# A two-layer audio tower on eight cores: which early loads stand in front of the first work, who issues the shift rows, and the durations by which the work is ordered

## The chip, the cores and the metric

The kernel runs on the 8 cores of one Trainium2 chip. Each core computes one of 8 samples, and no core exchanges anything with another. Time is device microseconds of the slowest core. The kernel before took 335.65 us, the median of three runs (333.68 to 337.61). The profiled execution took 333.63 us; its slowest core, core 0, has a span of 331.9 us.

## The reference, cut to what matters

For each sample (128 channels by 750 time steps, fp32) the reference computes:

```python
fwd = ewma(x);  bwd = ewma(x reversed) reversed          # carry = 0.1*x + 0.9*carry, first value x[0]
h = ((fwd + bwd) * 0.5).T @ W.T + b                      # 750 tokens of 256
h = h + attention0(layernorm(h))                         # 16 heads of 16, causal, softmax, Wo
h = h + experts(layernorm(h))                            # 8 experts, one chosen by argmax of logits
h = h + attention1(layernorm(h))                         # the same with rotary positions
h = h + int8_product(layernorm(h), rhs)                  # rows and columns scaled by their maxima / 127
```

The softmax of both layers is taken as it stands: a row's maximum is subtracted before the exponential. Everything is computed in fp32, or in sums of two or three bf16 parts that amount to it.

## The kernel before, in words

**Tiling.** The 750 tokens are six blocks of 125, and the blocks form three parts p = 0, 1, 2 of 250 tokens. Projections (`tok`, `xt`, `qk`, `v`, `ao`, `wo`, `logit`, `mask`, `w1`, `w2`, `qktok`) run block by block or part by part. A step is a tuple such as `("qk", layer, w, p)`, with w = 0 for queries and 1 for keys.

**Start.** SyncE (SP) issues all twelve loads in one go, L579. VectorE (DVE) runs `scan` (L1026 to L1037: scale x, two running sums, add them), then `b2` (L1044 to L1056: splits the experts' second bias into bf16 parts; it reads `misc`), then `tok` (L1065), which adds the bias to the products of TensorE (PE) and writes `res`. GpSimd (POOL) fills constants, the longest being `kp` (L973), then copies the identity (L976), the mask (L980) and, from `misc`, the pick matrices (L982).

**Queries and keys.** Each is split into three bf16 parts: high (ScalarE, ACT, L858), the rest (DVE, L1093), mid (ACT), low (DVE, L1104). SP writes the three together to DRAM (`out`, L584), waits until they have landed, and reads them back as six strips laid out by heads (`strips`, L593), so that one matmul with 96 rows gives the fp32 score.

**Maxima, then shift, then scores.** The search for row maxima goes in rounds. A round is a part and a range of heads: part 0 in one round of 16 heads, part 1 in two of 8, part 2 in four of 4, so 7 a layer. In a round, PE forms the scores (`max`, L693, with the mask added at L697), DVE takes the maxima (L1120, L1123) and splits them in three (L1138 to L1145), PE transposes them (`shift`, L706), ACT copies them out (`mt`, L858), and a DMA of SP (L598) puts them as three more rows under the queries. Only then may the scores proper of these heads run on PE (L721), whose rows now hold the shift; ACT takes the exponential (L909), POOL clears the diagonal (L1008), PE multiplies by the values (L739).

**Order.** Nothing is ordered by hand. `program()` simulates the five engines with the durations of the table `WORK`, one DMA time, a hop between engines and weights in `FIRST`, and picks at each moment the step with the longest way behind it; each engine then executes its own list in that order and waits by semaphores. Two rings of PSUM banks serve maxima (3 banks) and products (2), two more banks serve the scores. `FROM` gives the earliest time of steps that wait for loads.

Of the kernel before, what the change touches and what calls it, by code (L numbers as in the profile page):

```python
# [27 lines left out]
TB = 125  # L28
# [18 lines left out]
NSTRIP = len(Q_PARTS)  # L47
KROWS = NSTRIP * DH
# [3 lines left out]
ROUNDS = [(0, 0, H)] + [(1, h, H // 2) for h in (0, H // 2)] + [(2, h, GH) for h in range(0, H, GH)]  # L52
# [51 lines left out]

def score_steps(layer, p, g, k):

    return [("scores", layer, p, g, k, half) for half in range(GH * queries_of(p, k) // 500)]
# [7 lines left out]
def max_work(layer, r, u):  # L115
# [7 lines left out]
    "scan": [("DVE", 4.3)], "prepare": [("POOL", 2.5)], "b2": [("DVE", 3.6)],  # L123
    "bias1": [("PE", 0.4), ("DVE", 0.1), ("POOL", 2.0)],
    "rhs": [("DVE", 4.8)], "rhsturn": [("PE", 0.3), ("ACT", 0.5)], "rhsscale": [("PE", 0.3), ("ACT", 0.3)],
    "tok": [("PE", 1.0), ("DVE", 0.6)], "stats": [("DVE", 0.95), ("POOL", 1.35)], "apply": [("ACT", 1.0)],
    "xt": [("PE", 0.5), ("ACT", 0.5)],
    "qk": lambda layer, w, p: [("PE", (1.85, 0.5)[layer]), ("ACT", 0.5), ("DVE", 0.6)],
    "mid": [("ACT", 0.55)], "low": [("DVE", 0.6)], "out": [("SP", 0.47)],
    "strips": [("SP", 0.47 * NSTRIP)],  # L130
    "v": [("PE", 0.95), ("ACT", 0.3)], "max": max_work, "shift": [("PE", 0.1), ("ACT", 0.2), ("SP", 0.47)],
    "scores": score_work, "values": lambda layer, p, g, k: [("PE", queries_of(p, k) / 600 + 0.08)], "sums": [("ACT", 0.3)],
    "turn": [("PE", 0.48), ("DVE", 0.6)], "ao": [("PE", 0.5), ("ACT", 0.5)], "wo": [("PE", 0.95), ("DVE", 0.35)],
    "logit": [("PE", 0.15), ("DVE", 1.2)], "mask": [("PE", 0.1), ("ACT", 0.3)], "w1": [("PE", 2.1), ("ACT", 1.2)],
    "w2": [("PE", 2.0), ("DVE", 0.35)], "qktok": [("PE", 1.85), ("DVE", 1.9)], "quant": [("DVE", 2.6)],
    "qt": [("PE", 0.1), ("ACT", 0.45)], "ffn": [("PE", 0.3), ("DVE", 0.6)], "store": [("DVE", 0.6), ("SP", 0.47)],
}
LINE = 1.0
HOP = 0.2
DMA = 2.0  # L140

FIRST = {"shift": 100, ("scores", 0): 20, ("stats", 4): 30, ("values", 1): 10, ("max", 0): 10, "w1": -10,
         "stats": 20, "store": 5, "low": 20, ("turn", 0): 20, ("v", 0): -10}
# [13 lines left out]
def all_steps():  # L157
# [11 lines left out]
    def queries_keys(layer, p, *needs):  # L169
# [5 lines left out]
        for w in range(2):  # L175
            add(("out", layer, w, p), ("low", layer, w, p))
            add(("strips", layer, w, p), ("out", layer, w, p))
# [1153 lines left out]
```

## Time and profile before

| | |
|---|---|
| median of three runs | 335.65 us (333.68 to 337.61) |
| profiled execution | 333.63 us |
| its span, slowest core (fastest core) | 331.9 us (322.4 us) |
| busy share of the span: PE, DVE, ACT, POOL | 78%, 63%, 51%, 19% |
| bytes moved | 20.13 MB |

All times below are microseconds from the start of core 0's span unless another core is named. The busy figures are sums over a stretch; a matmul counts twice where it is fp32, since it then has two records.

### The profile page before, as it was taken

To read this page: it belongs to the slowest core of one execution; us is meant where nothing else is said; L and a number is where in the kernel's file an instruction comes from. 1 tells how busy PE (TensorE), PEld (TensorE's weight loads), DVE (VectorE), ACT (ScalarE), POOL (GpSimd) and SP (SyncE) were. 2 spreads that over 40 slices of the span, in tenths; PEclk is the share of its full clock that TensorE was granted. 3 is DMA by queue.
4 is the path that set the end of the run, shared out by engine and by line. 5 is a ranking of instruction groups with operands and counts; after the bars stand their busy time and mean duration, and the time that the engine had idled before them with its cause. 6 is when DMAs were issued, how large, how long until landed. Compare 5 with 4: busy or idle time off the path is not lost. (4 is left out here: it accounts for less than half of the span.)

```text
span 331.9 us, 5930 instructions; the slowest of 8 cores (322.4 to 331.9 us)
## 1 busy us (share of the span) xinstructions
PE 259.2 (78%) x2146; PEld 181.1 (55%) x2146; DVE 208.5 (63%) x640; ACT 170.3 (51%) x318; POOL 61.6 (19%) x132
## 2 busy tenths in 40 slices
PE   0405886819899999999997779799969999889711
PEld 0304765607666587675664558666637666454400
DVE  5535353836787786778256775569947899990141
ACT  9404451105585788855574262537545756755210
POOL 9014000203322313120020110313111312101010
PEclk9965897976999999999999989879998999995875
DMA  6960176852000000000014327000450000002001
GB/s 148 246 189 20 50 185 184 233 136 55 3 2 3 3 0 3 3 1 4 0 48 139 95 93 183 7 2 1 139 146 0 3 3 0 4 3 61 1 0 31
DMA packets 15208, 20.13 MB, mean 61 GB/s; under 512 B 2147, under 2 KB 12366, under 8 KB 15179
## 3 DMA queue, kind: packets, MB, share of 16 engines
q1 hardware_dynamic: 15179, 19.75, 21.6%
q8 instruction: 17, 0.28, 0.4%
q14 instruction: 12, 0.10, 0.1%
HBM read 14.23 MB, written 5.38 MB: 59 GB/s over the span
## 5 line engine op out<-in xcount | busy, mean ns | idle before, releaser
L909 ACT ACTIVATE probs<-st 125x500 f32<-125x500 f32 x168 | 91.9, 586 | 52.8 <-PE st L721 50.3
L1120 DVE CUSTOM_DVE_ANT_0 aside<-bank,causal 125x500 bf16<-125x500 f32 (+1 forms) x128 | 75.0, 609 | 17.8 <-PE bank L693 16.7
L693 PE MATMUL bank<-kp,qp 96*125 96x250 bf16 (+1 forms) x384 | 68.5, 275 | 10.0 <-DMA kp<-spread 9.5
L721 PE MATMUL st<-qp,kp 99*125 99x250 bf16 (+1 forms) x384 | 66.3, 281 | 11.6 <-DMA qp<-mt 8.2
L693 PEld LDWEIGHTS bank<-kp,qp 96*125 96x125 bf16 x384 | 47.0, 145 | 25.2 <-DMA kp<-spread 10.7
L1008 POOL TENSOR_SCALAR_AFFINE_SELECT probs<-probs 125x500 f32<-125x500 f32 x48 | 30.9, 646 | 148.6 <-ACT probs L909 148.3
L721 PEld LDWEIGHTS st<-qp,kp 99*125 99x125 bf16 x384 | 41.9, 146 | 28.5 <-ACT probs L909 11.3
L1123 DVE TENSOR_REDUCE mx<-bank 125x1 f32<-125x250 f32 (+2 forms) x88 | 41.5, 483 | 22.0 <-PE bank L697 12.4
L739 PE MATMUL acc<-probs,va 125*17 125x250 f32 (+1 forms) x768 | 53.5, 371 | 2.1 <-ACT probs L909 1.3
L865 ACT ACTIVATE xn<-res,offset,rstd 125x256 f32<-125x256 f32 x24 | 13.1, 592 | 25.3 <-POOL offset L999 25.2
L739 PEld LDWEIGHTS acc<-probs,va 125*17 125x17 f32 x768 | 15.3, 98 | 18.7 <-issue 9.6
L637 PE MATMUL bank<-w_first,hidden 128*125 128x256 f32 x12 | 5.6, 643 | 21.8 <-DVE hidden L1037 12.5
L1093 DVE TENSOR_TENSOR rest<-bank,parts 128x500 f32<-128x500 f32 x12 | 8.0, 673 | 17.6 <-ACT parts L858 17.6
L858 ACT ACTIVATE os<-acc 128x250 f32<-128x250 f32 x24 | 9.1, 380 | 17.1 <-PE acc L739 17.1
L858 ACT ACTIVATE xt<-bank 128x500 f32<-128x500 f32 (+1 forms) x21 | 12.4, 588 | 8.3 <-PE bank L620 4.4
L858 ACT ACTIVATE va<-bank 125x256 f32<-125x256 f32 x12 | 4.6, 383 | 23.3 <-PE bank L628 23.2
L637 PEld LDWEIGHTS bank<-w_first,hidden 128*125 128x125 f32 x12 | 3.7, 326 | 23.1 <-issue 12.5
L1085 DVE TENSOR_TENSOR res<-bank,res 125x256 f32<-125x256 f32 x18 | 7.6, 422 | 12.6 <-PE bank L628 7.2
L628 PE MATMUL bank<-w_o,xt 128*125 128x256 f32 x48 | 14.2, 427 | 1.3 <-ACT xt L858 0.7
L994 POOL TENSOR_SCALAR veps<-mv 125x2 f32<-125x2 f32 x15 | 3.4, 223 | 63.3 <-DVE mv L1080 63.0
L653 PE MATMUL bank<-xt,w_qvk 128*128 128x250 f32 x48 | 12.8, 427 | 1.8 <-DVE rest L1093 1.8
L786 PE MATMUL bank<-xt,w 128*128 128x250 f32 x48 | 13.5, 413 | 0.0
(128 smaller groups left out, 353.2 us busy)
## 6 DMA issues: line engine op xcount, KB each, us to landing
spread<-parts SPq DMA_DIRECT2D x12, 375.0 KB, 3.8
qp<-spread SPq DMA_DIRECT2D x36, 125.0 KB, 3.0
kp<-spread SPq DMA_DIRECT2D x36, 125.0 KB, 3.0
w<-in_w SPq DMA_DIRECT2D x2, 512.0 KB, 14.4
w_qvk<-in_wqvk SPq DMA_DIRECT2D x1, 768.0 KB, 13.4
w_qkv<-in_wqkv SPq DMA_DIRECT2D x1, 768.0 KB, 16.0
out<-res SPq DMA_DIRECT2D x3, 250.0 KB
w_o<-in_wo SPq DMA_DIRECT2D x2, 256.0 KB, 15.6
```

Source lines behind the costliest of these rows:

```text
L628: last = mm(o[0:TB, 0:D], xt[:, c, t * TB:(t + 1) * TB], weights[:, c], start=(c == 0), stop=(c == KC - 1))
L653: last = mm(o[:, c * TP:(c + 1) * TP], w_qvk[:, k, col:col + 128], xt[:, k, tokens(p)], start=(k == 0), stop=(k == KC - 1))
L693: last = mm(o[0:TB, j * n + k:j * n + k + w], qp[0:KROWS, p, h0 + j, i % BP * TB:(i % BP + 1) * TB], kp[layer][0:KROWS, (k0 + k) // TP, h0 ...
L721: last = mm(st[n % SBANKS][0:TB, j * nq:(j + 1) * nq], kp[layer][:, kb // BP, h, kb % BP * TB:(kb % BP + 1) * TB], qp[:, p, h, TP - nq:TP] ...
L739: last = mm(acc[32 * j:32 * j + DH + 1, a % ABANKS, TP - nq:TP], va[layer][:, kb, g * GH + j, :], probs[:, n % RING, j * nq:(j + 1) * nq], ...
L786: mm(to, w_1[:, k, m * 128:(m + 1) * 128], xt[:, k, tokens(p)], start=(k == 0), stop=False)
L858: return nc.scalar.activation(o, i, ACT.Copy)
L865: last = nc.scalar.activation(dst[:, t, :], src[:, t, :], ACT.Identity, bias=offset[:, t:t + 1], scale=rstd[:, t:t + 1])
L909: nc.scalar.activation(probs[:, chunk % RING, half * 500:(half + 1) * 500], st[n % SBANKS][0:TB, 0:500], ACT.Exp, scale=scale).then_inc(s_ ...
L1008: g.affine_select(out=o, in_=o, compare_op=ALU.is_ge, fill=0.0, base=0, pattern=[[0, GH], [1, TB]], channel_multiplier=-1).then_inc(s_mask ...
L1120: ins = v.tensor_tensor_reduce(masked[:, (layer * NUNITS + FIRST_UNIT[r] + u) % ASIDE, 0:n], o[0:TB, 0:n], causal[:, T - n:T], 1.0, NEG, A ...
L1123: ins = v.tensor_reduce(to, o[0:TB, 0:nh * n].rearrange("p (h t) -> p h t", h=nh), AX.X, ALU.max)
```

## The change

It has seven pieces.

1. **Loads.** Only x, `first`, `b_tok`, `wqvk` and the last 125 columns of the causal mask are loaded at the start; POOL fills the other mask columns with zeros. The other seven loads become a step `loads`, which SP reaches after the strips of layer 0's part 2. `b_tok` is spread over 128 partitions rather than 125. `b2`, `bias1` and the new POOL step `picks` come after `loads`.
2. **Scan.** x is no longer scaled beforehand: the first columns are divided by alpha, the two running sums read x itself, PE adds them by two products (12 matmuls instead of 6), and `tok` on DVE scales by alpha / 2.
3. **Part 0's queries and keys** go to DRAM as three DMAs each, one for each bf16 part, as soon as it exists; their strips follow in three groups.
4. **Part 0's maxima** take two rounds of 8 heads, so that there are 8 rounds a layer.
5. **Shift rows** are issued by ACT, right behind its copy.
6. **The ordering model** gets other durations, a queue of DMAs, and other `FIRST` and `FROM` values.
7. **Waits** follow from these (`misc` is awaited at `logit`, the pick matrices at `w1`).

```diff
+PIECES = (((0,), (1,), (2,)), ((0, 1, 2),), ((0, 1, 2),))
-ROUNDS = [(0, 0, H)] + [(1, h, H // 2) for h in (0, H // 2)] + [(2, h, GH) for h in range(0, H, GH)]
+ROUNDS = [(0, h, H // 2) for h in (0, H // 2)] + [(1, h, H // 2) for h in (0, H // 2)] + [(2, h, GH) for h in range(0, H, GH)]
...
-    "scan": [("DVE", 4.3)], "prepare": [("POOL", 2.5)], "b2": [("DVE", 3.6)],
+    "scan": [("DVE", 4.0)], "prepare": [("POOL", 0.7)], "picks": [("POOL", 0.9)], "b2": [("DVE", 2.8)],
...
+    "v": [("PE", 0.96), ("ACT", 0.3)], "max": max_work, "shift": [("PE", 0.15), ("ACT", 0.75)],
...
-FROM = {"scan": 3.7, "prepare": 9.0, "b2": 9.0, "bias1": 30.0, "rhs": 140.0, "w2": 30.0}
+FROM = {"scan": 4.7, "prepare": 10.0, "picks": 80.0, "b2": 80.0, "bias1": 75.0, "rhs": 140.0, "w2": 30.0}
...
+    add(("loads",), *[("strips", 0, w, NP - 1, 0) for w in range(2)])
+    add(("picks",), ("loads",), ("prepare",))
+    add(("b2",), ("loads",))
+    add(("bias1",), ("loads",))
...
+            def part_out(s, layer, w, p, piece):
+
+                q0, q1 = PIECES[p][piece][0], PIECES[p][piece][-1] + 1
+                sp.wait_ge((s_high, s_mid, s_low)[q1 - 1][layer], 2 * p + w + 1)
...
+                sp.dma_start(spread[layer, w, p, :, q0 * KC * TP:q1 * KC * TP],
+                             parts[w][(layer * NP + p) % 2][:, q0:q1].rearrange("p q c t -> p (q c t)"))\
+                    .then_inc(s_spread[layer][w][p][piece], 16)
...
-            def shift(s, layer, r):
-                await_done(sp, s)
-                p, h0, nh = ROUNDS[r]
-                sp.dma_start(qp[KROWS:SROWS, p, h0:h0 + nh, :], mt[0:3 * nh * BP, (layer * NR + r) % 2, :])\
-                    .then_inc(s_mrow[(layer * NR + r) % 2], 16)
...
+                for n, way in enumerate((fwd, bwd)):
+                    if p == 0:
+                        pe.wait_ge(s_scan, n + 1)
+                    for j, t in enumerate(blocks_of(p)):
+                        last = mm(o[0:TB, j * D:(j + 1) * D], way[:, t * TB:(t + 1) * TB], w_tok,
+                                  start=(n == 0 and j == 0), stop=(n == 1), skip_group_check=True)
...
                 consumed(copy(mt[0:3 * m, rr % 2, :], low_view(s)[0:3 * m, 0:TB]), s)
+                await_done(act, s)
+                p, h0, nh = ROUNDS[r]
+                act.dma_start(qp[KROWS:SROWS, p, h0:h0 + nh, :], mt[0:3 * m, rr % 2, :]).then_inc(s_mrow[rr % 2], 16)
...
+                g.memset(causal[:, 0:T - TB], 0.0).then_inc(s_zeros, 1)
...
-                v.tensor_scalar(xs, xin, ALPHA * 0.5, None, ALU.mult)
-                v.tensor_scalar(ends[:], xin[:, 0::T - 1], 0.5, None, ALU.mult).then_inc(s_xs, 1)
-                dve.wait_ge(s_xs, 1)
+                v.tensor_scalar(fwd[:, 0:1], xin[:, 0:1], 1.0 / ALPHA, None, ALU.mult)
+                v.tensor_scalar(bwd[:, T - 1:T], xin[:, T - 1:T], 1.0 / ALPHA, None, ALU.mult).then_inc(s_ends, 1)
```

What it moves on the engines is seen at three places.

DVE near the start of the program. Before, the eight instructions of `b2` (they read `misc`, or what was made of it) stand between the sum of the two directions (`hidden<-hidden`) and the first bias (`res<-bank,b_tok`); in the changed kernel the list begins as the second fence shows:

```order
L1037 TENSOR_TENSOR hidden<-hidden 128x250 x3
L1044 CAST b_2s<-misc 8x256
L1045 CAST hidden<-misc 8x256
L1046 CAST hidden<-misc 8x256
L1048 TENSOR_TENSOR hidden<-misc,hidden 8x256
L1050 TENSOR_TENSOR hidden<-misc,hidden 8x256
L1052 CAST b_2s<-hidden 8x256
L1054 CAST hidden<-hidden 8x256
L1056 TENSOR_TENSOR b_2s<-hidden 8x256
L1065 TENSOR_TENSOR res<-bank,b_tok 125x512 x2
```

```order
L1074 TENSOR_SCALAR hidden<-parts_0 128x1
L1075 TENSOR_SCALAR hidden<-parts_0 128x1
L1078 SCALAR_TENSOR_TENSOR hidden<-decay,hidden,parts_0 128x749
L1079 SCALAR_TENSOR_TENSOR hidden<-decay,hidden,parts_0 128x749
L1108 SCALAR_TENSOR_TENSOR res<-bank,b_tok 125x512
L1120 BN_STATS stats<-res 125x6 x2
L1124 BN_AGGR mv<-stats 125x2 x2
```

The instructions on `misc` and the scaling of x are gone from here; the bias of part 0 stands right behind the sums.

The first shift rows. Before, they are in SP's list behind the six query strips of part 2; in the changed kernel they are in ACT's list behind the copy `mt`:

```order
L593 DMA qp<-spread 16x8x500 x6
L598 DMA qp<-mt 3x32x125
L593 DMA kp<-spread 16x8x500 x6
L598 DMA qp<-mt 3x16x125 x2
L598 DMA qp<-mt 3x8x125 x4
```

```order
L899 ACTIVATE mt<-bank 48x125
L945 DMA qp<-mt 3x16x125
L954 ACTIVATE probs<-st 125x500
L899 ACTIVATE os<-acc 128x2x125
L954 ACTIVATE probs<-st 125x500 x2
```

No transfer of SP stands ahead of a shift any more, and an exponential of ACT stands behind each.

ACT late in layer 0's attention, where the experts' activation (`hidden<-bank,bias`, L932 before, L977 after) falls among the exponentials (`probs<-st`). Before, for the experts of part 1, and then the split of layer 1's first queries and keys (`parts_1`):

```order
L909 ACTIVATE probs<-st 125x500 x2
L932 ACT_TABLE_LOAD
L932 ACTIVATE hidden<-bank,bias 128x250 x4
L909 ACT_TABLE_LOAD
L909 ACTIVATE probs<-st 125x500 x2
L858 ACTIVATE parts_1<-bank 128x500
L858 ACTIVATE parts_1<-rest 128x500
L909 ACTIVATE probs<-st 125x500 x4
```

and after the change, for the experts of parts 0 and 1:

```order
L977 ACT_TABLE_LOAD
L977 ACTIVATE hidden<-bank,bias 128x250 x4
L954 ACT_TABLE_LOAD
L954 ACTIVATE probs<-st 125x500 x4
L977 ACT_TABLE_LOAD
L977 ACTIVATE hidden<-bank,bias 128x250 x2
L954 ACT_TABLE_LOAD
L954 ACTIVATE probs<-st 125x500
L977 ACT_TABLE_LOAD
L977 ACTIVATE hidden<-bank,bias 128x250 x2
L954 ACT_TABLE_LOAD
```

The experts of part 0 stood two groups of heads earlier before; now those of both parts stand in the last group. Nine table loads stand in the whole list instead of seven, and layer 1's `parts_1` now comes only after the last exponential of layer 0.

## Rows read from the trace of the kernel before

**Rows 1.** The page: PE's busy tenths and its granted clock in 40 slices.

```profile
PE   0405886819899999999997779799969999889711
...
PEclk9965897976999999999999989879998999995875
```

**Rows 2.** Busy time by stretch (PE, PEld, DVE, ACT, POOL, clock, DMA share, GB/s).

```profile
0.00:74.70 74.70, 36.26 (x207) 28.56 (x207) 36.20 (x76) 25.59 (x30) 14.48 (x36) 0.83 0.57 155
...
74.70:332.00 257.30, 222.95 (x1939) 152.51 (x1939) 172.27 (x564) 144.71 (x288) 47.08 (x96) 0.92 0.12 33
175.00:215.00 40.00, 31.99 (x216) 24.58 (x209) 25.29 (x68) 17.49 (x34) 4.67 (x13) 0.94 0.39 107
```

**Rows 3.** Timeline, 0 to 45 us: start, duration, engine, line, idle before it.

```profile
2.64 5.10 POOL L973 MEMSET kp<- 3x6000 f32 x1
4.35 3.79 DVE L1026 TENSOR_SCALAR parts<-parts 128x750 f32<-128x750 f32 x1 [2.89 <-DMA parts<-in_x]
...
10.04 1.75 DVE L1031 TENSOR_TENSOR_SCAN hidden<-decay,ends,parts 128x749 f32<-128x749 f32 x1
...
12.50 3.58 PE L637 MATMUL bank<-w_first,hidden 128*125 128x256 f32 x8 [12.50 <-DVE hidden L1037]
...
21.43 0.28 DVE L1044 CAST b_2s<-misc 8x256 bf16<-8x256 f32 x1 [8.42 <-DMA misc<-in_misc]
...
24.65 1.29 DVE L1065 TENSOR_TENSOR res<-bank,b_tok 125x512 f32<-125x512 f32 x2
...
32.29 5.50 PE L653 MATMUL bank<-xt,w_qvk 128*128 128x250 f32 x16
```

**Rows 4.** Two of these DVE instructions on other cores: core 6, then core 2.

```profile
5.01 3.14 DVE L1026 TENSOR_SCALAR parts<-parts 128x750 f32<-128x750 f32 x1 [3.55 <-DMA parts<-in_x]
...
17.34 0.28 DVE L1044 CAST b_2s<-misc 8x256 bf16<-8x256 f32 x1 [4.33 <-DMA misc<-in_misc]
```

**Rows 5.** Timeline, 52 to 75 us: from the first maxima to the first scores.

```profile
52.79 0.27 PE L693 MATMUL bank<-kp,qp 96*125 96x125 bf16 x1 [3.66 <-DMA kp<-spread]
...
53.52 0.68 DVE L1123 TENSOR_REDUCE mx<-bank 125x4 f32<-125x500 f32 x1 [3.62 <-PE bank L697]
...
64.70 0.18 DVE L1138 TENSOR_SCALAR ms<-mx 125x32 bf16<-125x32 f32 x1
...
66.10 1.87 PE L693 MATMUL bank<-kp,qp 96*125 96x250 bf16 x10
...
66.49 0.26 ACT L858 ACTIVATE mt<-bank 96x125 bf16<-96x125 bf16 x1
...
70.68 0.83 SPq L598 DMA_DIRECT2D qp<-mt  x1
...
74.72 1.09 PE L721 MATMUL st<-qp,kp 99*125 99x250 bf16 x4 [6.75 <-DMA qp<-mt]
```

**Rows 6.** DMA issues by line (duration ns min/median/max) and the last shift in the chain.

```profile
L593 SPq DMA_DIRECT2D kp<-spread x36: 555/600/607, 45.9 to 244.4; - x36
...
L598 SPq DMA_DIRECT2D qp<-mt x14: 698/716/833, 70.7 to 296.8; - x14
...
296.78 2.07 DMA qp<-mt
```

**Rows 7.** Between the layers: last and first exponential, a table load, products of `qktok`.

```profile
174.99 0.58 ACT L909 ACTIVATE probs<-st 125x500 f32<-125x500 f32 x1
...
178.93 1.88 PE L805 MATMUL bank<-w_qkv,xt 128*125 128x512 f32 x4
...
211.79 1.28 ACT L909 ACT_TABLE_LOAD   x1 [0.84 <-PE st L721]
213.09 1.07 ACT L909 ACTIVATE probs<-st 125x500 f32<-125x500 f32 x2
```

**Rows 8.** Products of the experts' bias, reductions of part 0's maxima.

```profile
L676 PE MATMUL bank<-misc,w 128*64 128x1 f32 x32 | 1.1, 199 | 0.0
L1123 DVE TENSOR_REDUCE mx<-bank 125x4 f32<-125x500 f32 x8 | 5.3, 675 | 7.0 <-PE bank L697 7.0
```

More of the change, by code:

```diff
@@ L130 @@
[L130 to L134, printed above, removed]
@@ new lines @@
+    "xt": [("PE", 0.45), ("ACT", 0.5)],
+    "qk": lambda layer, w, p: [("PE", (1.7, 0.5)[layer]), ("ACT", 0.5), ("DVE", 0.6)],
+    "mid": [("ACT", 0.55)], "low": [("DVE", 0.6)], "out": [("SP", 0.5)],
+    "strips": lambda layer, w, p, piece: [("SP", ISSUE * len(strips_of(w, p, piece)))], "loads": [("SP", 3.5)],
+    "v": [("PE", 0.96), ("ACT", 0.3)], "max": max_work, "shift": [("PE", 0.15), ("ACT", 0.75)],
+    "scores": score_work, "values": lambda layer, p, g, k: [("PE", 0.69 if queries_of(p, k) == TP else 0.44)],
@@ L140 @@
-DMA = 2.0
+HOP = 0.15
+ISSUE = 0.65
+BEGIN = 1.6
+SHIFT = 1.6
+MOVE = {"out": lambda layer, w, p, piece: 0.65 * len(PIECES[p][piece]), "store": lambda p: 2.0, "loads": lambda: 15.0,
+        "strips": lambda layer, w, p, piece: 0.62 * len(strips_of(w, p, piece))}
 FIRST = {"shift": 100, ("scores", 0): 20, ("stats", 4): 30, ("values", 1): 10, ("max", 0): 10, "w1": -10,
-         "stats": 20, "store": 5, "low": 20, ("turn", 0): 20, ("v", 0): -10}
-FROM = {"scan": 3.7, "prepare": 9.0, "b2": 9.0, "bias1": 30.0, "rhs": 140.0, "w2": 30.0}
+         "stats": 20, "store": 5, "low": 20, ("turn", 0): 20, ("v", 0): -10, "out": 50, "strips": 50}
@@ L175, in queries_keys @@
         for w in range(2):
-            add(("out", layer, w, p), ("low", layer, w, p))
-            add(("strips", layer, w, p), ("out", layer, w, p))
+            for piece, made in enumerate(PIECES[p]):
+                add(("out", layer, w, p, piece), (("qk", "mid", "low")[max(made)], layer, w, p))
+                add(("strips", layer, w, p, piece), ("out", layer, w, p, piece))
         for t in blocks_of(p):
@@ L274, in way_of @@
             behind = [way_of(u) for u in users[s]]
-            way[s] = sum(d + (DMA if e == "SP" else 0) + HOP for e, d in work[s]) + max(behind + [0])
+            way[s] = sum(d + HOP for _, d in work[s]) + moved(s) + max(behind + [0])
             if s in after:
@@ L308, in ready @@
                 return None
+        if s[:2] == ("xt", 2) and not begun["logit", s[2]]:
+            return None
         if s[0] == "scores":
@@ L347, in program @@
         else:
-            ended[s] = at + d + (DMA if e == "SP" else 0)
+            ended[s] = at + d
+            if s[0] == "shift":
+                ended[s] += SHIFT
+            if s[0] in MOVE:
+                ended[s] = queue = max(queue, at + BEGIN + ISSUE) + MOVE[s[0]](*s[1:])
             del waiting[s]
@@ L591, in strips @@
+            def strips(s, layer, w, p, piece):
+                sp.wait_ge(s_spread[layer][w][p][piece], 16)
+                for strip in strips_of(w, p, piece):
+                    q = (Q_PARTS, K_PARTS)[w][strip]
                     to = (qp, kp[layer])[w][strip:KROWS:NSTRIP, p]
@@ L606, in _ @@
             load()
-            walk("SP", {"out": part_out, "strips": strips, "shift": shift, "store": store})
+            walk("SP", {"out": part_out, "strips": strips, "store": store, "loads": loads})
             sp.wait_ge(s_stored, NP * 16)
```

107 lines of the change are left out of this document (55 added, 52 removed).

## The prediction, on record before the run

> **What bounds the kernel now.** I read the page's forty slices first [rows 1]. From the tenth slice on, 75 us into the span, PE is at eight or nine tenths nearly everywhere; before that it is not. So I cut the span where the first scores proper run, at 74.72 [rows 5]. Ahead of the cut PE is busy 36.3 of 74.7 us; behind it, 223.0 of 257.3 with 34.3 idle, ScalarE 144.7 and VectorE 172.3 [rows 2]. Behind the cut PE is the bound; ahead of it a chain of waits is. The timeline gives that chain.
>
> (1) VectorE has its two running sums by 11.8, yet the first bias is added at 24.65: the instructions of `b2` stand in between and the first of them waits 8.42 us for `misc` until 21.43 [rows 3]. PE's first products wait with it. On core 2 `misc` was there at 17.34 [rows 4], so this wait also spreads the cores.
> (2) From that bias to the first product of maxima it takes 28.1 us, 24.65 to 52.79 [rows 3, 5].
> (3) From there to the first scores it takes 21.9 us [rows 5]. All of part 0's maxima come first (to 64.70), then the split and the copy `mt` (to 66.75). SP issues the shift only at 70.68, behind six strips, and it lands 4.0 us later, where 2.07 is seen when the queue is empty [rows 5, 6].
>
> **What the change is worth, piece by piece.** First the new time of the cut.
>
> Start. x lands at 4.35, but the scaling of 750 columns there takes 3.79 us and ends at 8.14, 0.40 after POOL's fill of `kp` ends at 7.74. On core 6 x landed at 5.01 and the instruction ended at 8.15 all the same [rows 3, 4]. So it waited for POOL and then took 0.4. SBUF — State Buffer of the Trainium skill, section Who interferes with whom, says as much: a one-source VectorE instruction in a two-port mode and a GpSimd instruction lock each other out for their whole length; by it the removed scaling of all columns wins nothing if the scaling of one column still waits. The change keeps two one-column scalings ahead of the sums. No row shows one column under a fill. Bounds: they wait like the 750 columns, or they take 0.4 right after 4.35. I take the wait, since the nearest row is the same operation at the same place. POOL also gets 625 more columns to fill first; at the 5.10 us of 6000 columns that is 0.5, so the fill ends at 8.3. Then 0.4 for the scalings, 1.75 for each of the two sums (nothing on them changes) and two products of the second direction at 0.9 each (3.58 for four, [rows 3]): the bias starts at 8.3 + 0.4 + 3.5 + 1.8 + 0.1 = **14.1** rather than 24.65. Without the wait it is 10.1.
>
> Bias to first maxima. Two biases stood ahead of the first statistics, now one: 0.65 less. The high parts leave for DRAM before the low ones exist. But SP still issues twelve strips at 0.60 = 7.2 us behind the last small store, and the two stores of part 1 now stand among them and can make it wait for part 1's low parts. I take 27.0 for 28.1; bounds 24 and 30. `w_qvk` is in time, for only 1.5 MB are loaded early.
>
> First maxima to first scores. 0.7 to the first result; six reductions instead of twelve at 0.68 [rows 8], 4.1; the split, four small instructions, 0.9; transposition and copy 1.2 (before, 64.70 to 66.75 less the split); the shift, no longer behind strips in SP's list, 2.07 to 4.0 [rows 5, 6]; I take 3.1 since SP's strips of part 2 still use the DMA engines. Sum 10.0; bounds 8.5 and 13.
>
> The cut moves to 14.1 + 27.0 + 10.0 = **51.1**, that is 23.6 us earlier.
>
> Now what lies behind it, 257.3 us before.
> - Work that was done ahead of the cut and is not any more: the seven units of part 1's maxima, 2.6 us of PE (1.87 for five, [rows 5]), and the experts' bias, 1.1 [rows 8]. PE is the bound there: **+3.7**. The doubled first products lie ahead of the cut and are in the 14.1.
> - ScalarE issues 16 shifts. One cost SP 0.72 [rows 6]; with the wait for its own copy (0.26, [rows 5]) ScalarE stands still about 0.98 us each, 15.7 us in all, with exponentials behind it. ScalarE is busy 56% behind the cut, and two banks of scores and the products between them cover most of a stop. I take a fifth: **+3**. Bounds 0 and +15.
> - Two more table loads at 1.28 [rows 7]: **+1**; bounds 0 and 2.6. They lie where experts and exponentials alternate.
> - Two more rounds of part 0: a split, a transposition and a copy each, beside other work on three engines: **+0.5**.
> - Between the layers, from the last exponential at 174.99 to the next at 213.09 [rows 7], PE idles 8.0 us in 175 to 215 [rows 2]: it runs out of work while strips and shifts travel. The new order leaves more work there: two `qktok` at 1.9 [rows 7], the first queries and keys, two `w2`, about 10 us. It leaves the attention of layer 0, where PE is the bound, so it is not paid twice, and it can fill the idle time. Against that, part 0's chain for layer 1 now starts only after the attention. I take **-4**; bounds -8 and +8.
> - The late loads (3.4 MB) travel from about 53 us, under 15 to 20 us of work that does not need them. Their first user, `wo` of part 0, comes tens of us later. Nothing, unless they hold up shifts (rival 2). DMA: Bandwidth & Descriptors of the Trainium skill, section Issuing engines are not separate DMA queues, says that transfers of ScalarE and SP share the same 16 engines and that issuing from two saves issue time alone. By that rule the new place cannot shorten the travel itself, and the sum would lose the 0.9 us that I took off 4.0.
>
> Sum: 257.3 + 3.7 + 3 + 1 + 0.5 - 4 = 261.5; with the cut 51.1 + 261.5 = 312.6 of span, against 331.9: 19.3 less. The profiled run took 1.7 more than its span and lies 2.0 under the median of the runs shown, so I take the 19.3 off the median: 335.65 - 19.3 = **316 us**.
>
> **Rivals.**
> 1. The gain is larger: one-column scalings do not wait (-4.0), and ScalarE's stops are covered (-3): 309. For it: ScalarE's share of 56%. Against: core 6 ended at the same moment as core 0. Chance 0.13.
> 2. Shifts held up by loads. The 3.4 MB move while the second round of part 0 and the first of part 1 send their rows; if these take as long as they do behind strips (4.0) or twice that, and the search for maxima has no other work for PE, two shifts cost 2 to 4 us each: 316 + 6 = 322. Chance 0.10.
> 3. Between the layers it gets longer. Part 0's way from experts to strips was covered by attention before; now it lies open. The first way took 27 + 10 us with the same DMAs; PE's work of about 30 us covers it only if its banks come free in time. At the bound +8 instead of -4: 328. Chance 0.14.
> 4. Slower than before. ScalarE's queue becomes the bound behind the cut: each shift waits for its bank, holds the exponentials behind it, and PE, whose two banks of scores are then full, stops as well. The order was computed with 0.75 us for it. The gain of 19.3 + 3 is used up when a shift costs PE 1.4 us, and at 1.7 us each, 27 us, the kernel takes 340. For it: the exponentials stand right behind each issue. Against: the whole stop is about 0.98 us, and PE has other work. Chance 0.03.
> 5. Nothing is gained though the start is earlier: the time comes back in the middle, where every step has a new place, by two stalls of the kind of [rows 2] in 175 to 215. 334. Chance 0.04.
>
> **How the numbers follow.** The forecast, 311 to 321, has 0.56, the rivals the rest. The median comes from the likeliest case: 316. The range takes in rivals 1 to 3 up to 10 us on the low side and 12 on the high: 307 to 328, which leaves out rivals 4 and 5 and the far end of 3. A change of 1% is 3.4 us, about what the runs of this kernel can tell from none. Faster by more than that, below 332.3: the forecast and rivals 1, 2 and 3, 0.93. Within 1%: 0.04. Slower: 0.03.
>
> **What would show it.** Right: VectorE's first bias near 14 on all cores alike (10 says that one column does not wait); the first product of maxima near 41; the first scores near 51; two sums that start only after POOL's fill; shifts that land 2 to 4 us after ScalarE's copy; PE's idle time behind the cut near 35 us, less than 8 between the layers. Wrong: a first product of maxima after 44, which would mean that SP waited for part 1's parts with part 0's strips behind them; scores on PE that wait for exponentials behind each shift; PE idle over 12 us between the layers; or cores still 9.5 us apart, so that the spread was not from `misc`. The sum fails most easily in the middle, where I price a new order of 1200 instructions with one number.

## The result, and the profile after

The changed kernel is slower. It took 343.1 us (median of 5 runs, 339.5 to 343.9), the kernel before, beside it, 334.75 us; the ratio is 1.027, 95% interval 1.021 to 1.033. I had predicted 316. Some executions are disturbed, with a lower granted clock on half of the chip, so the ratios below compare the undisturbed ones alone, while the times are medians of all (which shows most in e7), and the profiles of e9 and e15 are of slightly disturbed ones. Each ratio is to the kernel before, run beside it on the same chip. The profiled execution took 339.47 us; its slowest core, core 7, has a span of 337.7 us, 5.8 more than before.

The page of the changed kernel, core 7: busy time and share by engine, then the slices that answer to [rows 1].

```profile
PE 271.8 (80%) x2160; PEld 183.9 (54%) x2160; DVE 205.7 (61%) x643; ACT 175.3 (52%) x322; POOL 62.0 (18%) x133
...
PE   1888648697999999895995889988799998998611
...
PEclk9999965585999999999797699999599999589975
DMA  7128999800000000000001746116400100001001
```

PE works from the first microseconds on, but its granted clock stands at 0.5, the lower level of 1.2 GHz, in the seventh and eighth slices (51 to 68 us), at 0.6 in the one before and at 0.5 again in the tenth, and its busy time in the whole span has grown by 12.6 us (259.2 to 271.8) for nearly the same work. Cut at the first scores (51.09), the last exponential of layer 0 (161.70) and the first of layer 1 (220.05), the windows are, with the columns of [rows 2]:

```profile
0.00:51.09 51.09, 32.61 (x174) 25.65 (x174) 25.84 (x52) 25.54 (x30) 12.54 (x35) 0.95 0.67 144
51.09:161.70 110.61, 96.30 (x876) 66.54 (x877) 68.77 (x255) 68.89 (x132) 22.95 (x42) 0.89 0.15 41
161.70:220.05 58.35, 50.86 (x279) 35.22 (x277) 33.46 (x80) 20.67 (x40) 7.39 (x20) 0.88 0.32 80
220.05:337.70 117.65, 91.99 (x833) 56.49 (x833) 77.58 (x258) 60.20 (x121) 19.13 (x36) 0.88 0.11 28
```

The cut came where it was forecast: 51.09, with 51.1 on record. Everything was lost behind it: 286.6 us there against 257.3 before and 261.5 forecast. Of the 25.1 us too many, 12.5 are busy time (239.2 against 223.0 + 3.7) and 12.6 idle time (47.4 against 34.8).

To compare kernels, I read four stages off every core: start (to the first exponential), attention of layer 0 (to its last exponential), between the layers (to the next exponential), layer 1. "Work" is PE's busy time multiplied by the granted clock of the stage, what it would be at full clock; the rest of the busy time is "lost to the clock". Medians of the 8 cores of one profiled run, in us:

| | start | attention 0 | between | layer 1 | all work | lost to the clock | idle |
|---|---|---|---|---|---|---|---|
| before | 73.3 | 100.0 (clock 0.975) | 37.8 | 117.0 | 238 | 19 | 70 |
| changed | 51.7 | 108.2 (0.895) | 57.1 | 117.1 | 242 | 26 | 65 |
| one round (e8) | 54.9 | 97.5 (0.973) | 59.2 | 111.4 | 242 | 20 | 63 |
| fastest (e18) | 54.8 | 97.1 (0.977) | 49.1 | 108.3 | 242 | 12 | 55 |

The start gained 21.6 us, 17 of them idle time. But idle time in all fell by 5 only (10.7 came back in layer 0's attention), the clock took 7 more, and there are 4 us more work.

The start itself. Timeline of core 7:

```profile
3.20 5.10 POOL L1019 MEMSET kp<- 3x6000 f32 x1
5.21 0.15 DVE L1074 TENSOR_SCALAR hidden<-parts 128x1 f32<-128x1 f32 x1 [3.75 <-DMA parts<-in_x]
...
5.46 1.78 DVE L1078 TENSOR_TENSOR_SCAN hidden<-decay,hidden,parts 128x749 f32<-128x749 f32 x1
...
11.16 0.69 DVE L1108 SCALAR_TENSOR_TENSOR res<-bank,b_tok 125x512 f32<-125x512 f32 x1 [2.26 <-PE bank L674]
...
39.02 0.27 PE L731 MATMUL bank<-kp,qp 96*125 96x125 bf16 x1 [1.66 <-DMA kp<-spread]
```

One column does not wait for POOL: it takes 0.15 us in the middle of the fill. The bias comes at 11.16, not 14.1. Then the shift of the first round and what PE does about it, same core:

```profile
44.67 0.27 ACT L899 ACTIVATE mt<-bank 48x125 bf16<-48x125 bf16 x1 [6.89 <-PE bank L744]
44.97 1.21 ACTq L945 DMA_DIRECT2D qp<-mt  x1
...
51.09 1.09 PE L759 MATMUL st<-qp,kp 99*125 99x250 bf16 x4 [3.50 <-DMA qp<-mt]
...
55.29 0.73 ACTq L945 DMA_DIRECT2D qp<-mt  x1
...
63.33 0.89 PE L759 MATMUL st<-qp,kp 99*125 99x250 bf16 x3 [3.10 <-DMA qp<-mt]
```

The transfers take 6.1 and 8.0 us from issue to use, where 2.07 was seen with the DMA engines nearly idle [rows 6] (0.05 busy from 290 to 300 us of the kernel before) and I took 3.1. PE waits 3.50 and 3.10 us for them. Two windows of core 7 show what surrounds them, and how the attention ends:

```profile
46.00:70.00 24.00, 16.41 (x108) 11.62 (x110) 8.96 (x30) 6.99 (x15) 3.82 (x6) 0.51 0.86 219
140.00:160.00 20.00, 14.68 (x92) 10.59 (x92) 1.52 (x5) 16.37 (x27) 1.27 (x2) 1.00 0.00 1
```

From 46 to 70 the DMA engines are 0.86 busy with strips and loads, PE has two waits and a clock of 0.51. From 140 to 160 VectorE works 1.52 us of 20: the maxima of layer 0 are all found, and PE has little besides the scores, which wait for ScalarE. PE's longest waits from 140 to 161.7 us (total, times, longest), then ScalarE there, same core:

```profile
PE st L759 <- ACT probs L954: 4.0, 3, 1.8
PE bank L827 <- ACT xt L899: 1.2, 1, 1.2
```

```profile
145.57 1.28 ACT L977 ACT_TABLE_LOAD   x1
146.87 1.55 ACT L977 ACTIVATE hidden<-bank,bias 128x250 f32<-128x250 f32 x4
148.44 1.28 ACT L954 ACT_TABLE_LOAD   x1
149.73 2.24 ACT L954 ACTIVATE probs<-st 125x500 f32<-125x500 f32 x4
151.99 1.28 ACT L977 ACT_TABLE_LOAD   x1
```

Six table loads (ScalarE fetches the table of the other function) stand in 15 us, because both parts' experts were put into the last group of heads.

### The profile page after: what moved, and what is told of

Its sections match the earlier page's. It is cut to its first block and busy times, and to the rows that moved or that the text cites. A ratio compares the mean times of both kernels' runs of the same rounds, so it can differ in the third digit from the quotient of the medians.

```text
span 337.7 us, 5994 instructions; the slowest of 8 cores (329.2 to 337.7 us)
## 1 busy us (share of the span) xinstructions
PE 271.8 (80%) x2160; PEld 183.9 (54%) x2160; DVE 205.7 (61%) x643; ACT 175.3 (52%) x322; POOL 62.0 (18%) x133
## 5 line engine op out<-in xcount | busy, mean ns | idle before, releaser
L759 PE MATMUL st<-qp,kp 99*125 99x250 bf16 (+1 forms) x384 | 67.4, 288 | 19.0 <-DMA qp<-mt 10.1
L731 PE MATMUL bank<-kp,qp 96*125 96x250 bf16 (+1 forms) x384 | 71.7, 288 | 4.3 <-DMA kp<-spread 1.7
L731 PEld LDWEIGHTS bank<-kp,qp 96*125 96x125 bf16 x384 | 48.1, 151 | 23.3 <-issue 11.8
L777 PE MATMUL acc<-probs,va 125*17 125x250 f32 (+1 forms) x768 | 54.6, 374 | 2.0 <-POOL probs L1056 0.6
L846 PE MATMUL bank<-w_qkv,xt 128*125 128x512 f32 x24 | 14.9, 759 | 0.9 <-DVE xh L1242 0.5
L827 PE MATMUL bank<-xt,w 128*128 128x250 f32 x48 | 12.0, 380 | 2.4 <-ACT xt L899 1.2
L674 PE MATMUL bank<-w_first,hidden 128*125 128x256 f32 x24 | 7.4, 481 | 7.4 <-DVE hidden L1078 7.4
L662 PE MATMUL bank<-w_o,xt 128*125 128x256 f32 x48 | 12.5, 385 | 0.7 <-ACT xt L899 0.7
L838 PE MATMUL bank<-w,hidden 128*125 128x256 f32 x48 | 12.4, 406 | 0.1
L691 PE MATMUL bank<-xt,w_qvk 128*128 128x250 f32 x48 | 10.8, 378 | 1.6 <-DVE rest L1137 0.9
```

Source lines behind the costliest of these rows:

```text
L662: last = mm(o[0:TB, 0:D], xt[:, c, t * TB:(t + 1) * TB], weights[:, c], start=(c == 0), stop=(c == KC - 1))
L731: last = mm(o[0:TB, j * n + k:j * n + k + w], qp[0:KROWS, p, h0 + j, i % BP * TB:(i % BP + 1) * TB], kp[layer][0:KROWS, (k0 + k) // TP, h0 ...
L759: last = mm(st[n % SBANKS][0:TB, j * nq:(j + 1) * nq], kp[layer][:, kb // BP, h, kb % BP * TB:(kb % BP + 1) * TB], qp[:, p, h, TP - nq:TP] ...
L777: last = mm(acc[32 * j:32 * j + DH + 1, a % ABANKS, TP - nq:TP], va[layer][:, kb, g * GH + j, :], probs[:, n % RING, j * nq:(j + 1) * nq], ...
L838: mm(o[0:TB, 0:D], ghid[p % 2][:, m, j * TB:(j + 1) * TB], w_2[:, m, :], start=(m == 0), stop=False)
L846: last = mm(o[0:TB, :], xt[:, c, t * TB:(t + 1) * TB], w_qkv[:, c, 0:2 * D], start=(c == 0), stop=(c == KC - 1))
```

## The experiments

Theories: **A** the new order places the experts late; **B** the late loads hold the shifts up; **C** ScalarE's issues cost; **D** strips hold the shifts up; **E** the clock gives the gain back; **G** two rounds for part 0 are the loss.

Most edits change what the scheduler reads, and so move the lists of several engines; only e4, e5 and e6 (against the changed kernel) and e9 and e10 (against e8) leave all lists but SP's as they were, and e13 keeps e8's on purpose.

### First: order table, loads, issuer

**e1**, old durations (loads late, and so on, kept):

```diff
-WORK = {...the change's durations...}
+WORK = {...those of the kernel before...}
```

> The changed kernel with the durations of the ordering table put back to those of the kernel before (late loads, pieces, two rounds, ScalarE's issue and the queue rule stay). Theory A, the table decides: the first experts come earlier and 36 instead of 52 steps of TensorE lie between the last score product of layer 0 and the first of layer 1, so the gap between the layers' exponentials falls from 58 us to 38 to 44 and the time from 343 to 323 to 329 us, ratio to the kernel before 0.97 to 0.98. Theory B, the gap is long because of what the shift transfers and loads cost, not because of the table: the gap stays above 52 us and the time at 338 to 344, ratio 1.01 to 1.03.

342.6 us, ratio 1.031 (1.023 to 1.039). The gap between the layers did shrink, from 57.1 to 38.0, and nothing was won: the attention grew to 116.3 and layer 1 to 125.9. The work that left the gap lies elsewhere. The start was 59.5 instead of 51.7. A gap full of work is no loss by itself; my theory A in this form fell.

**e2**, all loads at the start again:

```diff
-            def loads(s):
-                for name, dst, src in (("misc", ...
+                # the seven loads stand in load(), behind causal
...
-FROM = {..., "picks": 80.0, "b2": 80.0, "bias1": 75.0, ...}
+FROM = {..., "picks": 55.0, "b2": 55.0, "bias1": 55.0, ...}
```

> The changed kernel with all seven late loads issued at the start again; the order on every engine keeps its 52 steps between the layers. Theory B, the loads starve the first attention steps: the shift transfers land within 3 us, TensorE's idle time in layer 0's attention falls from 14 us to about 5, its granted clock between 50 and 80 us rises from 0.62, and the attention from 51 us ends 8 to 10 us sooner; the start itself may lose up to 5 us, in sum 334 to 340 us. Theory A, the table decides: layer 0's part changes by under 4 us, the gap stays at 58 us and the time at 341 to 347.

343.3 us beside 334.7 of the kernel before, a ratio of about 1.026 without an interval, as the changed kernel. The first expert products keep their places in PE's list, though other steps move, and nine table loads remain. Start 52.4, attention 110.4 with 13.5 us idle. TensorE's waits on core 0, 36 to 100 us (total, times, longest):

```profile
PE st L755 <- DMA qp<-mt: 5.7, 3, 3.7
```

against 8.5 with the loads late (core 7). PE now waits for the second shift on no core. The loads are some of the delay and, within about a per cent, none of the time: B fell.

**e3**, both edits together (`FROM` 10, 9 and 30 for `picks`, `b2` and `bias1`, near the values of before):

```diff
-WORK = {...the change's durations...}
-            def loads(s):
+WORK = {...those of the kernel before...}
+                # the seven loads stand in load()
```

> The changed kernel with the loads at the start and the durations of the kernel before in the ordering table: what is left of the change is the new scan, pieces, two rounds and ScalarE's issue. Theory A with B: gap between the layers 38 us as before, layer 0's attention as before or 3 us longer, start about 20 us shorter, so 316 to 322 us, ratio 0.95. Theory A alone (loads cost nothing late): the same as the kernel with the old numbers and late loads within 3 us. Theory C, the start's gain is given back by the pieces and rounds themselves: 332 us or more.

338.1 us, ratio 1.016 (1.006 to 1.027). Start 62.9 and gap 33.5, but layer 0's attention 112.1, layer 1 123.0.

**e4**, SyncE issues the shifts, all other orders untouched:

```diff
-                act.dma_start(qp[KROWS:SROWS, p, h0:h0 + nh, :], mt[...]).then_inc(s_mrow[rr % 2], 16)
+                sp.dma_start(...)      # a step of SP, at the place that the model gives it
```

> The changed kernel with the 16 shift transfers issued by SyncE's queue, every other engine's order untouched. Theory C, ScalarE's issues cost: 0.73 to 1.2 us each leave ScalarE, half of them where it is the bound, so 5 to 8 us are won if the shifts don't stand behind strips. Theory B, the shifts' lateness counts: behind the strips of part 2 the first shifts land later, first scores at 55 us or more instead of 51, and the time grows by 2 to 6 us. If neither counts the time stays within 2 us of 343.

338.2 us, ratio 1.011 (0.995 to 1.026). Less than the changed kernel, but the intervals overlap. PE still waits for the transfers; the first is of use 6.0 us after its issue, against 6.5 in the changed kernel (medians of 8 cores). The waits on core 1, 36 to 100 us:

```profile
PE st L767 <- DMA qp<-mt: 6.6, 3, 3.9
```

### Then: clock, strips, start, rounds

**e5**, fills in the waits for the first three shifts:

```diff
+                        need(pe, s_exp, SCORES[s] - SBANKS + 1)
+                        for _ in range(FILL.get((layer, ROUND_OF[p, g]), 0)):   # 20, 12, 10
+                            mm(st[SCORES[s] % SBANKS][0:TB, 0:TP], kp[0][0:KROWS, 0, 0, 0:TB],
+                               kp[0][0:KROWS, 0, 0, 0:TP], start=True, stop=True, ...)
```

> The changed kernel with 20, 12 and 10 products of 375 columns put into TensorE's waits for the first three shift transfers of layer 0; they write into score banks that the real scores then overwrite. Theory E, the start's gain is given back by TensorE's clock (in the changed kernel it stands at 0.5 from 46 to 69 us and again from 77 to 83, because of the waits at 48, 60 and 76 us): the clock in layer 0's attention rises from 0.895 towards 0.96, the busy time there falls by 6 to 9 us and the time from 343 to 334 to 338 us. Theory F, those stretches are limited by the transfers and not by the clock: the clock rises but the first exponentials of part 1 come no sooner, and the time stays at 341 to 346.

337.6 us, ratio 1.016 (1.010 to 1.021), 1.1% less than the changed kernel though PE does 42 products more. The window 46 to 70, core 0:

```profile
46.00:70.00 24.00, 22.20 (x177) 15.96 (x175) 11.74 (x44) 8.21 (x17) 5.03 (x8) 0.72 0.89 221
```

The clock there is 0.72 instead of 0.51, in the whole attention 0.95 instead of 0.895, and its median length 104.0 instead of 108.2. All lists are unchanged, so E holds: by the middle values for about two fifths of the loss, though the two intervals leave 0.3% to 1.9%.

**e6**, e4 with part 2's strips behind the second shift:

```diff
+ORDER["SP"] = [s for s in ORDER["SP"] if s not in STRIPS2]
+AT = ORDER["SP"].index(("shift", 0, 1)) + 1
+ORDER["SP"][AT:AT] = STRIPS2
```

> The changed kernel with shifts on SyncE's queue and the 12 strips of part 2 issued behind the shift of the second round instead of before it. Theory D, the first shifts land late because the DMA engines are full of strips that nobody needs yet: the shift of round 0 lands 2 to 3 us after its issue instead of 6, the waits for shifts in the first 80 us fall from 8 to under 3 us and the layer 0 attention is 4 to 6 us shorter than with shifts on SyncE's queue alone: 331 to 335 us. If the waits stay, the engines are full for another reason (part 1's strips) and the time stays at 337 to 340; if part 2's strips now come too late, a wait for kp<-spread shows near part 2's first maxima.

341.7 us, ratio 1.018 (1.011 to 1.024). Core 0, 30 to 100 us:

```profile
PE st L771 <- DMA qp<-mt: 7.6, 3, 4.9
```

The sum stays, but the waits have changed places. In order: the first shift's use, the third shift's issue, its use.

```profile
49.11 1.09 PE L771 MATMUL st<-qp,kp 99*125 99x250 bf16 x4 [1.85 <-DMA qp<-mt]
...
70.23 0.79 SPq L644 DMA_DIRECT2D qp<-mt  x1
...
75.93 0.68 PE L771 MATMUL st<-qp,kp 99*125 99x250 bf16 x2 [4.91 <-DMA qp<-mt]
```

From issue to use the first shift took 4.9 us against 6.0 in e4, the third 6.8 against 2.7 (medians of 8 cores): part 2's strips, and the loads that stand behind them, now travel beside the third. So D is right for a single shift, and the edit won nothing because it moved the delay from one shift to another.

**e7**, of the change only the short start (scan and late loads), with the expert constants allowed from 55 us:

```diff
-ROUNDS, PIECES, WORK, issue of the shift: those of the change
+ROUNDS = [(0, 0, H)] + ...
+PIECES = (((0, 1, 2),), ((0, 1, 2),), ((0, 1, 2),))
+WORK = {...those of the kernel before...}
+sp.dma_start(qp[KROWS:SROWS, ...], mt[...])
```

> Of the change only the short start: new scan, seven loads issued late; the parts sent together, one round of 16 heads for part 0, shifts on SyncE's queue and the durations of the kernel before. The start without pieces and rounds: first scores near 64 us instead of 75. Theory E (clock) and D (transfers in the way of the attention's start): by then the strips have nearly all landed, so layer 0's attention keeps under 5 us of idle time and a clock over 0.93, and most of the 10 us stays: 325 to 329 us. Rival, any earlier cut is given back wherever it comes from: 333 to 340 us.

340.9 us, ratio 1.007 (1.000 to 1.013). The start was 62.1, 11 us shorter; attention 112.2 against 100.0 before, its clock 0.91 against 0.975. Layer 1 fell to 108.8 and the gap grew to 48.0. So even the plain part of the change, alone, is given back.

**e8**, one round of 16 heads for part 0, all else as changed:

```diff
-ROUNDS = [(0, h, H // 2) for h in (0, H // 2)] + ...
+ROUNDS = [(0, 0, H)] + ...
```

> The changed kernel with part 0's maxima in one round of 16 heads again. First scores come later by the 6 reductions that the second half needs, near 58 to 60 us instead of 51, and one wait for a shift transfer falls away. Theory E with D: TensorE's idle time behind the cut falls by 5 us or more and the clock there rises, so the time is the same or up to 5 us better, 337 to 343. Rival, the two rounds are a plain gain: the time grows by 4 to 8 us, to 347 to 351.

329.8 us, ratio 0.984 (0.977 to 0.990): faster than before, far below what either side expected. The page of its core 3:

```profile
PE   1888646969899999895995699988999999997711
...
PEclk9999975878999999999896979999799959999755
```

Against the changed kernel: start +3.2, attention -10.7, layer 1 -5.7, between +2.1. Here the two rounds bring 3 us ahead of the first scores and cost 14 behind them.

### Why the two rounds cost

**e12**, the reverse of that edit alone, in the kernel before:

```diff
-ROUNDS = [(0, 0, H)] + ...
+ROUNDS = [(0, h, H // 2) for h in (0, H // 2)] + ...
```

> The kernel before with one edit, part 0's maxima in two rounds of 8 heads. Theory G, two rounds cost more than they bring: in the changed kernel they were worth minus 3 us at the start and plus 13 us behind (10.7 in layer 0's attention with the clock at 0.895 instead of 0.97, 5.7 in layer 1, less 2 between), so here the first scores come 4 to 6 us earlier and the time grows by 4 to 10 us, ratio 1.01 to 1.03. Rival, two rounds only cost beside strips that still travel (the changed kernel's start): the time falls by 2 to 5 us, ratio 0.985 to 0.995.

356.9 us, ratio 1.072 (1.067 to 1.077). The start is 6.9 us shorter; attention takes 116.8, layer 1 146.7 with a clock of 0.82. Its page, core 4, against [rows 1]:

```profile
PE   0326749759999999989986989979888897988721
...
PEclk9955996985598999999999969989999596996565
```

But this edit also gives the scheduler new steps, and so moves all other work. **e13** separates that: two rounds, each engine in the order of one round, with the second shift directly behind the first:

```diff
+# ORDER is computed with one round; then ROUNDS and what hangs on it are set to two
...
+def split(s):
+    if s[0] == "max":
+        return [("max", s[1], s[2] + 1, s[3])] if s[2] else [("max", s[1], s[3] // 6, s[3] % 6)]
+    if s[0] == "shift":
+        return [("shift", s[1], s[2] + 1)] if s[2] else [("shift", s[1], 0), ("shift", s[1], 1)]
+    return [s]
+ORDER = {e: [n for s in steps for n in split(s)] for e, steps in ORDER.items()}
```

> The changed kernel with part 0's maxima in two rounds, but every engine in the order that one round gives: the second shift stands directly behind the first, on TensorE, ScalarE and its queue. Theory G1, the additional shift itself costs (transposition, copy, 0.73 us of issue, its transfer): 2 shifts more, no more than 3 us, so 330 to 333 us against 329.8 for one round, and the other 10 us come from the order. Theory G2, the price is in the shift's transfers: 337 us or more.

327.8 us, ratio 0.993 (0.989 to 0.998). Of the 4.3% between the changed kernel and e8, 3.3% come from the order that two rounds give and about 0.9% (0.1 to 1.7 by the two intervals) from the two more shifts. Its window on core 0:

```profile
46.00:70.00 24.00, 17.50 (x154) 12.72 (x153) 16.27 (x56) 8.86 (x19) 5.04 (x8) 0.78 0.89 229
```

In the same 24 us, with the DMA engines as full, PE executes 154 records against 108, and VectorE finds maxima for 16.27 us against 8.96. In the changed order PE stands at the scores of the first 8 heads with all of part 1's maxima queued behind them; here three of these are ahead and the next ones stand between the scores.

### Which of the rest helps

**e9**, e8 with fills:

```diff
+FILL = {("scores", 0, 0): 8, ("scores", 0, 1): 10, ("scores", 0, 2): 7, ("shift", 0, 0): 14, ("max", 0, 1): 14}
```

> One round of 16 heads for part 0, and products of 375 columns in TensorE's early waits (14 ahead of the first shift's transposition, 14 ahead of part 1's first maxima, 8, 10 and 7 ahead of the scores of the first three rounds of layer 0). Theory E, the clock: with one round it stood at 0.5 from 46 to 59 us and from 70 to 77 us; filled, it stays near 1 there and the 12 us of products in those stretches take about half, so 4 to 6 us come off the 329.8 us of one round: 324 to 326, ratio to the kernel before 0.965 to 0.975. Theory F (transfers bound that stretch: part 1's strips land when they land): 328 to 331.

329.7 us, ratio 0.986 (0.976 to 0.995): nothing. With one round the attention has a clock of 0.97 without them.

**e10**, e8 with the diff of e4, SyncE's shifts:

> One round for part 0, and the shift transfers issued by SyncE. Moving them was worth about 5 us with two rounds (338.2 against 343.1), but within the spread of the runs. Theory C, ScalarE's 0.73 to 1.2 us per issue cost: again 3 to 5 us, 325 to 327 us. Rival, with two rounds it only brought the transfer of round 1 forward: nothing now, 328 to 332.

325.2 us, ratio 0.977 (0.973 to 0.982), against 0.984 (0.977 to 0.990). As in e4 the issuer points the same way, 0.7% here and 1.6% there, and both times the intervals overlap.

**e11**, e8 with part 0's split parts sent together, and **e14**, the same in e10:

```diff
-PIECES = (((0,), (1,), (2,)), ((0, 1, 2),), ((0, 1, 2),))
+PIECES = (((0, 1, 2),), ((0, 1, 2),), ((0, 1, 2),))
```

> One round for part 0, and its three split parts sent together again. If the pieces bring the first strips forward, the first maxima come 1 to 3 us later without them (strips queue behind each other anyway while the DMA engines are full) and the time is 330 to 333 us. If they are worth nothing: 329 to 331.

> One round, shifts on SyncE, parts of part 0 sent together (the pieces undone; durations of the change kept). With ScalarE's issue the pieces were worth 6 us (336.2 against 329.8). Pieces worth it again: 329 to 333 against 325.2. Worth nothing by themselves (the first strips wait for full DMA engines anyway): 324 to 327.

336.2 us (ratio 1.010, 1.006 to 1.015) and 334.1 us (1.006, 1.000 to 1.011). The pieces are worth 2.7% and 2.8%, but not as meant: the start is no longer without them (53.3 against 54.9; 53.8 against 57.3). The loss is the attention, 106.2 and 106.0 against 97.5 and 96.6, clock 0.90 against 0.97. This edit too moves PE's list, and no run here holds the list fixed, so the order is an open rival to the pieces themselves. One row of e14, core 6, shows the beginning of its attention, with a long wait for the first shift:

```profile
53.86 1.09 PE L767 MATMUL st<-qp,kp 99*125 99x250 bf16 x4 [6.41 <-DMA qp<-mt]
```

**e15**, e10 with the diff of e1, the durations of before:

> One round, shifts on SyncE, pieces kept, the durations of the kernel before in the ordering table. With two rounds the table was worth nothing either way (342.6 against 343.1): 323 to 328 us. Rival, the old durations bring the second and third rounds' maxima and shifts too late while the early attention lacks filling work: 333 to 341 as in the start alone (340.9), with a clock under 0.93 in layer 0's attention.

327.1 us, ratio 0.987 (0.981 to 0.992). The start is 63.1 against 57.3, the attention 101.7 against 96.6, the gap 47.7 against 59.6. The new durations are at most a small gain here (0.9%, the intervals just touch) and none in e1.

**e16**, e10 with the expert constants allowed earlier, and **e17**, this edit alone in the changed kernel:

```diff
-FROM = {..., "picks": 80.0, "b2": 80.0, "bias1": 75.0, ...}
+FROM = {..., "picks": 55.0, "b2": 55.0, "bias1": 55.0, ...}
```

> One round, shifts on SyncE, and the times from which the ordering model may place the expert constants put from 75 and 80 to 55 us, which places the first expert products some 60 TensorE steps earlier. Theory A, late experts make the gap between the layers: gap under 56 us instead of 59.6 and the time 320 to 324 against 325.2. Rival, TensorE is busy there anyway, work only moves between attention and gap: 324 to 327.

> The changed kernel (two rounds, ScalarE's issue) with only the times from which the ordering model may place the expert constants put from 75 and 80 to 55 us. If late experts are a loss of their own, ScalarE-bound idle time of TensorE near 140 to 160 us (9 us of idle time in layer 0's attention with one round, 3.4 with the edit) goes here too: 335 to 339 us instead of 343. Rival, it only pays once the rounds are one: 341 to 345.

319.6 us (ratio 0.964, 0.955 to 0.973) and 332.5 us (0.997, 0.992 to 1.002). Alone in the changed kernel this takes off 3.0%, all of the loss. The window that was short of work, e17's core 6:

```profile
140.00:160.00 20.00, 18.74 (x168) 12.72 (x161) 7.16 (x30) 13.26 (x27) 2.63 (x6) 1.00 0.01 2
```

PE 18.74 of 20 against 14.68, VectorE 7.16 against 1.52, ScalarE 13.26 against 16.37. The attention of this core ends at 153.0, so the window reaches into the gap; in the last 20 us of the attention itself PE is busy 19.0 against 15.4 (medians of 8 cores). The experts of part 0 come some 60 steps of PE earlier, and two table loads stand in the attention instead of six, five in the whole list instead of nine. In e16 the attention's idle time is 3.4 us against 9.1 in e10. The gap did not shrink (60.9 and 60.2): the gain is mostly in the attention (7.8 us in e17, 6.6 in e16). So late experts were a loss, but by what they did to the end of the attention.

**e18**, e16 with precedence for the first expert products:

```diff
-FIRST = {..., "w1": -10, ...}
+FIRST = {..., "w1": 30, ...}
```

> One round, shifts on SyncE, expert constants from 55 us, and 30 us of precedence to the first expert products in the ordering model, which leaves 50 instead of 58 TensorE steps between the layers. Theory A, the gap itself counts: gap 3 to 5 us shorter than 60.9 and the time 314 to 318 against 319.6. Rival, the gap is only where the work lies while TensorE is busy on both sides of it: 318 to 323.

315.8 us, ratio 0.947 (0.936 to 0.958): the fastest, 5% under the kernel before. Gap 49.1, attention 97.1, layer 1 108.3. Its page, core 2:

```profile
PE   1878881789899999999886899888998998998601
...
PEclk9979995599999999999999699999999999799975
```

The clock shows one long break where the changed kernel has several. It was not measured side by side with e16, and their intervals overlap a little; that e18 is the better of the two is likely, not shown.

## Why the prediction was wrong, point by point

- **Start, 24.65 to 14.1.** It came at 11.16: the one-column scalings did not wait, rival 1's first half; the 10.1 of that case and an x that came 0.9 later on this core (5.21 for 4.35) give it. The rule that I cited, SBUF — State Buffer of the Trainium skill, section Who interferes with whom, speaks of two-port modes; this row, one column of 0.15 us during a fill from 3.20 to 8.30, is not held up. The measurement decides; whether one column takes such a mode at all, no run here shows.
- **Bias to first maxima, 27.0.** 27.9 (11.16 to 39.02). Right.
- **First maxima to first scores, 10.0.** 12.1, inside the bounds. The missed term is the shift's travel, 6.1 for 3.1; the other terms were 0.9 shorter than I took them. I weighed DMA: Bandwidth & Descriptors of the Trainium skill, section Issuing engines are not separate DMA queues; by its rule the second issuer shortens no travel, and the trace agrees: 0.86 of the engines' time was taken and the row took longer than the 4.0 of [rows 5].
- **The cut, 51.1.** 51.09, but only by luck: 2.9 us won in the start and 2.9 lost in the two steps behind it (0.9 and 2.1) cancel.
- **Moved work, +3.7.** Work behind the first exponential grew by 6.1 (205.3 to 211.4, medians). Too low by 2.4.
- **The clock, no term at all.** This is the first failed step. I took the durations as the rows have them and the 0.92 behind the cut as given [rows 2]. Work behind the first exponential lost 25 us to the clock against 15 before (busy time less work, medians). e5 shows that about 1.1% of the time was this.
- **Two more rounds, +0.5.** The second failed step. Their own cost is about 0.9%, or 3 us, with an interval (0.1% to 1.7%) that just takes in the 0.5. The order they bring cost 3.3% more (e13). I priced the instructions of a step and not the work that PE no longer has ahead of its waits.
- **Between the layers, -4.** The third. PE's idle time there is 7.5 us, "less than 8" as I wrote, but it was 7.2 before, so no idle time was filled; the gap is longer by 19 us and full of work, the first half of rival 3. I read the gap where I should have read what the experts leave behind in the attention, which has 10.7 us of new idle time. e17 takes 6.0 of them back and 3.0% of the time; on core 7, 5.0 us are waits for the second and third shift (3.10 and 1.89).
- **Issues by ScalarE, +3.** They took 0.73 to 1.2 us each. e4 and e10 point to 2 to 5 us; not resolved. Rival 4's 1.4 us for each of 16 would be 22 us, which these two exclude.
- **Two more table loads, +1.** They are there, nine for seven. What counted was where they stood: six in the last 16 us of the attention, with PE short of other work (e17).
- **Late loads, nothing, and rival 2.** The loads are 3.1 MB, not 3.4. They held up the second shift, as rival 2 says (8.0 us; no core waits for it in e2, nor in e4, where SP issues it ahead of the loads), though e2 shows that this was not what cost.
- **Rival 5** had the mechanism, "the time comes back in the middle, where every step has a new place", at 0.04 and with the price of two stalls. My last sentence said that the sum would fail there; the chance did not follow from it. A start that is 20 us shorter moves every step of layer 0, and I let a reordering of everything weigh nothing in the range.
- **Cores less far apart.** They are 8.5 us apart, 9.5 before. The spread was not from `misc`.
- **The range, 307 to 328.** Ten below 316 is 306. Its high end was set by rivals 2 and 3, and the loss to the clock and to the new order had no part in it.

The three losses overlap: undoing the rounds alone gives 4.3%, earlier experts alone 3.0%, both with SyncE's issue 6.3%. What stays open: why the pieces pay in the attention and not at the start (or whether it is the list that they bring), and how far the orders themselves, apart from the causes above, scatter the time. e12 shows that one edit to the scheduler's input can move it by 7%.

## What to carry to other kernels

Where PE is busy 80% and runs its list in order, a shorter start is only worth what the list can use: count the work that stands between each transfer's issue and its first user before pricing the start. Price such a reordering by the busy time, the idle time and the clock of each stage, and hold one kernel's order fixed (as e13 does) to tell a step's own cost from the order's. A longer gap between stages says little while PE is busy in it; a stretch in which the helper engine (here VectorE) has no work can be the sign that filling work has run out. And when a transfer is moved out of the way of one that matters, look at what it now travels beside (e6).

## What was unexpected of the hardware

- A VectorE scaling of 128x1 took 0.15 us in the middle of POOL's 5.10 us fill, though the one of 750 columns had ended just after it [rows 3, 4].
- A shift of 12 KB took 6.1 and 8.0 us to be of use with the DMA engines 0.86 busy, where one of 6 KB took 2.07 with them nearly idle [rows 6].
- PE's granted clock was 0.51 over 46 to 70 us though PE was busy 16.41 of the 24 us; with 42 more products in the waits it was 0.72.
